# Layer 0's attention in one order laid out on durations, with the products with V of two key blocks together

## The diff under test

The order of the items comes from a list scheduler: it keeps when each engine and buffer is free, by a duration for each item, and has TensorE take next whatever can begin first. The products with V of two key blocks are allowed only once both blocks are ready. The last key/value head takes its second half of the queries first. The scores go through four banks, where narrow ones (the first half) take one and wide ones two. The rows of minima go to q's stack in one transfer a unit, where there were eight; q's stack is laid out by halves, and each group's q is loaded in six transfers where there were three. The load of q for the third head now comes behind the first unit's minima, and the load of Wo behind the third's. The diff, cut to its core:

```diff
-                        load_stack(sp, q_first, q_scr, 0, GH, (0, 1, 0), stacked)
+                        for i in range(2):
+                            load_stack(sp, q_first[:, i, :, :], q_scr[:, :, i * HALF:(i + 1) * HALF], 0, GH, (0, 1, 0), stacked)
...
+UNITS0 = [(g, h) for g in range(KV) for h in ((0, 1) if g < KV - 1 else (1, 0))]
+RING0, PT0, LEAD0 = 3, 5, 3
...
+def layer0_order():
...
+    HOP, CHANGE = 70, 90
+    free = {"PE": 0.0, "ACT": 0.0, "DVE": 0.0, "POOL": 0.0}
+    order = {"PE": [], "ACT": [], "DVE": [], "POOL": []}
+    done = {}
+    def run(engine, item, ready, cost):
+        start = max(free[engine], ready)
+        free[engine] = start + cost
+        done[item] = start + cost + HOP
+        order[engine].append((start, item))
+    s_todo = [("S", u, qb, j) for u, (g, h) in enumerate(UNITS0) for qb in range(4 * h, 4 * h + 4) for j in range(GH)]
+    m_todo = [("M", u) for u in range(2 * KV)]
+    t_todo = [("T", u, kb, j) for u, (g, h) in enumerate(UNITS0) for kb in range(4 * h + 4) for j in range(GH)]
+    v_todo = [("PV", u, kb) for u, (g, h) in enumerate(UNITS0) for kb in range(4 * h + 4)]
+    c_todo = [("C", u) for u in range(2 * KV)]
+    s_home, s_after = score_banks()
+    ring_free, pt_free, landed = [0.0] * RING0, [0.0] * PT0, {}
+    n_s, n_ring, n_quad, n_pv, pv_free = 0, 0, 0, 0, 0.0
+    while c_todo:
+        able = []
+        if s_todo and (s_todo[0][1] < LEAD0 or ("T", s_todo[0][1] - LEAD0, 0, 0) in done):
+            before, g = s_after[n_s], UNITS0[s_todo[0][1]][0]
+            at = done["EXP", 2 * g - 5, 7, GH - 1] + 9000 if g > 2 else 0.0
+            able.append((max(at, done["MAX", before] if before is not None else 0.0), free["DVE"], s_todo[0]))
+        if m_todo and ("P", m_todo[0][1]) in done:
+            able.append((max(done["P", m_todo[0][1]], ring_free[n_ring % RING0]), free["ACT"] - 600, m_todo[0]))
+        if t_todo and t_todo[0][1] in landed and (t_todo[0][3] or pt_free[n_quad % PT0] is not None):
+            able.append((max(landed[t_todo[0][1]], ring_free[n_ring % RING0]), free["ACT"], t_todo[0]))
+        if v_todo:
+            _, u, kb = it = v_todo[0]
+            full = lambda kb: done.get(("D", u, kb) if kb // 4 == UNITS0[u][1] else ("EXP", u, kb, GH - 1))
+            at = full(kb if kb % 2 else kb + 1)
+            if at is not None:
+                able.append((max(at, pv_free if kb == 0 else 0.0), free["ACT"] + 600, it))
+        if ("E", c_todo[0][1]) in done:
+            able.append((max(done["E", c_todo[0][1]], ring_free[n_ring % RING0]), free["ACT"] + 300, c_todo[0]))
+        start = min(max(at, free["PE"]) for at, _, _ in able)
+        ready, _, it = min((e for e in able if e[0] <= start + 30), key=lambda e: e[1])
+        u = it[1]
+        h = UNITS0[u][1]
+        if it[0] == "S":
+            s_todo.pop(0)
+            w = (it[2] + 1) * P
+            run("PE", it, ready, w / 2.4 + 25 * -(-w // HALF))
+            run("DVE", ("MAX", n_s), done[it], 1.05 * w + 231)
+            if not s_todo or s_todo[0][1] != u:
+                run("POOL", ("P", u), done["MAX", n_s], 480)
+            n_s += 1
+        elif it[0] == "M":
+            m_todo.pop(0)
+            run("PE", it, ready, 120)
+            run("ACT", it, done[it], 260)
+            ring_free[n_ring % RING0] = done[it]
+            landed[u] = done[it] + 3000
+            n_ring += 1
+        elif it[0] == "T":
+            t_todo.pop(0)
+            kb, j = it[2:]
+            w = width0(h, kb)
+            run("PE", it, ready, w / 2.4 + 25)
+            run("ACT", ("EXP", u, kb, j), max(done[it], 0.0 if j else pt_free[n_quad % PT0]), 0.825 * w + 176)
+            ring_free[n_ring % RING0] = done["EXP", u, kb, j]
+            n_ring += 1
+            if j == GH - 1:
+                pt_free[n_quad % PT0] = None
+                n_quad += 1
+                if kb // 4 == h:
+                    run("POOL", ("D", u, kb), done["EXP", u, kb, j], 640)
+        elif it[0] == "PV":
+            v_todo.pop(0)
+            kb = it[2]
+            run("PE", it, ready, width0(h, kb) / 0.6 + 60 + CHANGE)
+            pt_free[n_pv % PT0] = done[it]
+            n_pv += 1
+            if kb == 4 * h + 3:
+                run("ACT", ("E", u), done[it], 590)
+                pv_free = done["E", u]
+        else:
+            c_todo.pop(0)
+            run("PE", it, ready, 300)
+            run("ACT", it, done[it], 600)
+            ring_free[n_ring % RING0] = done[it]
+            n_ring += 1
+            run("DVE", ("R", u), done[it], 260)
+            run("POOL", ("N", u), done["R", u], 620)
+    flat = lambda engine: [it for _, it in sorted(order[engine], key=lambda e: e[0])]
+    pe = flat("PE")
+    ring = {it: r for r, it in enumerate(it for it in pe if it[0] in ("M", "T", "C"))}
+    act = [("T", *it[1:]) if it[0] == "EXP" else it for it in flat("ACT")]
+    tiles = [it for it in pe if it[0] == "S"]
+    dve = [tiles[it[1]] if it[0] == "MAX" else it for it in flat("DVE")]
+    return pe, act, dve, flat("POOL"), ring
+def score_banks():
+    home, after, users, at = [], [], [None] * 4, 0
+    for g, h in UNITS0:
+        for n in range(4 * GH):
+            at += at % 2 if h else 0
+            home.append((at % 4, h + 1))
+            mine = [at % 4 + i for i in range(h + 1)]
+            after.append(max((users[b] for b in mine if users[b] is not None), default=None))
+            for b in mine:
+                users[b] = len(home) - 1
+            at = (at + h + 1) % 4
+    return home, after
+def width0(h, kb):
+    return HALF - P * (kb % 4) if kb // 4 == h else HALF
...
+    last_kb = lambda u: 4 * UNITS0[u][1] + 3
+    s_home, s_after = score_banks()
+
+    def score_bank(n, c0, c1):
+        bank = s_home[n][0]
+        return core.slots[bank // 2][:, bank % 2 * HALF + c0:bank % 2 * HALF + c1]
+
 
...
-        q_stack = [q_first] + [sb(f"q_stack{i}", [P, GH, T], F32R) for i in range(1, QBUFS)]
+        q_stack = [q_first] + [sb(f"q_stack{i}", [P, 2, GH, HALF], F32R) for i in range(1, QBUFS)]
         pt = [sb(f"pt{i}", [P, GH, HALF]) for i in range(PT)]
-        junk = [sb(f"junk{i}", [P, T]) for i in range(2)]
-        low = [sb(f"low{i}", [P, GH, 4]) for i in range(3)]
+        junk = sb("junk", [P, 2 * T])
+        low = [sb(f"low{i}", [P, GH, 4]) for i in range(LEAD0 + 1)]
         mm = [sb(f"mm{i}", [P, P]) for i in range(2)]
...
-                    load_stack(sp, buf, q_scr, g * GH, (g + 1) * GH, (0, 1, 0), sem)
+                    for h in range(2):
+                        load_stack(sp, buf[:, h, :, :], q_scr[:, :, h * HALF:(h + 1) * HALF], g * GH, (g + 1) * GH, (0, 1, 0), sem)
                     if g >= QBUFS:
-                        sp.dma_start(buf[DIMS:DIMS + 2, :, :].bitcast(F32),
-                                     buf[DIMS + 2:DIMS + 4, :, :].bitcast(F32)).then_inc(sem, 16)
-
-                for g in range(1, QBUFS):
-                    sp.wait_ge(zeros_set, g)
-                    load_q(g)
-                sp.dma_start(wo_raw[:, :, :], wo.rearrange("(k p) n -> p k n", p=P)).then_inc(wo_loaded, 16)
+                        sp.dma_start(buf[DIMS:DIMS + 2, :, :, :].bitcast(F32),
+                                     buf[DIMS + 2:DIMS + 4, :, :, :].bitcast(F32)).then_inc(sem, 16)
+
+                sp.wait_ge(zeros_set, 1)
+                load_q(1)
                 for u in range(UNITS):
-                    g, h = u // 2, u % 2
+                    g, h = UNITS0[u]
                     sp.wait_ge(ring_free, ring["M", u] + 1)
-                    for j in range(GH):
-                        for part in range(2):
-                            row = DIMS + part
-                            r = (2 * j + part) * 4
-                            sp.dma_start(q_stack[g % QBUFS][row:row + 1, j, h * HALF:(h + 1) * HALF].bitcast(F32)
-                                         .rearrange("p (b n) -> p b n", n=P),
-                                         mrow[u % 2][r:r + 4, :].bitcast(F32)).then_inc(m_landed[u % 2], 16)
+                    sp.dma_start(q_stack[g % QBUFS][DIMS:DIMS + 2, h, :, :].bitcast(F32).rearrange("s j (b n) -> s (j b) n", n=P),
+                                 mrow[u % 2][:, :].bitcast(F32)).then_inc(m_landed[u % 2], 16)
+                    if u == 0:
+                        sp.wait_ge(zeros_set, 2)
+                        load_q(2)
+                    if u == 2:
+                        sp.dma_start(wo_raw[:, :, :], wo.rearrange("(k p) n -> p k n", p=P)).then_inc(wo_loaded, 16)
...
-                        parts = mm[u % 2][:, 0:8 * GH].rearrange("p (j s b) -> p j s b", s=2, b=4)
-                        pool.tensor_copy(parts[:, :, 0, :].bitcast(F32R), low[u % 3][:, :, :]).then_inc(m_hi, 1)
+                        parts = mm[u % 2][:, 0:8 * GH].rearrange("p (s j b) -> p s j b", s=2, b=4)
+                        pool.tensor_copy(parts[:, 0, :, :].bitcast(F32R), low[u % (LEAD0 + 1)][:, :, :]).then_inc(m_hi, 1)
```

(66 more changed lines are left out.)

## The computation

```python
q = (resid @ Wq).reshape(B, T, N_HEADS, D_HEAD).transpose(0, 2, 1, 3)      # T 1024, 32 heads of 16
k = (resid @ Wk).reshape(B, T, N_KV_HEADS, D_HEAD).transpose(0, 2, 1, 3)   # 8 heads
v = (resid @ Wv).reshape(B, T, N_KV_HEADS, D_HEAD).transpose(0, 2, 1, 3)
q = q * cos + _rotate_half(q) * sin
k = k * cos + _rotate_half(k) * sin
qg = q.reshape(B, N_KV_HEADS, GROUP, T, D_HEAD)                            # GROUP 4
att = jnp.einsum('bhgqd,bhkd->bhgqk', qg, k) / math.sqrt(D_HEAD)
att = jnp.where(causal, att, -jnp.inf)
probs = jax.nn.softmax(att, axis=-1)
ctx = jnp.einsum('bhgqk,bhkd->bhgqd', probs, v)
out = ctx.reshape(B, N_HEADS, T, D_HEAD).transpose(0, 2, 1, 3).reshape(B, T, D_MODEL) @ Wo
```

## The kernel as it stood

| | |
|---|---|
| median of 3 runs | 1977.3 us (1975.05 to 1977.9) |
| profiled execution, its own time | 1976.33 us |
| span of its profile | 1974.6 us |
| mean granted TensorE clock | 0.945 |
| TensorE, VectorE, ScalarE, GpSimd busy | 87%, 54%, 40%, 32% of the span |

### Profiler output for the unedited kernel

How to read it: one execution, slowest core, us unless ns; L and a number is a source line. 1 busy time by engine, 2 the same in 40 slices (tenths; PEclk the granted TensorE clock), 3 DMA queues, 4 the chain that set the end, 5 groups by cost and what they waited for, 6 DMA issues and landing times. The chain is left out here.

```text
span 1974.6 us, 28147 instructions
## 1 busy us (share of the span) xinstructions
PE 1718.1 (87%) x8961; PEld 1333.1 (68%) x8961; DVE 1069.6 (54%) x2265; ACT 794.8 (40%) x1735; POOL 637.0 (32%) x617
## 2 busy tenths in 40 slices
PE   5969999981899976899999999999999999999775
PEld 4735555460677755787877877777878778778553
DVE  3466767518455554554555544545555555455644
ACT  3126666643222212544434533444444345344331
POOL 3022221204233322443433533442533334323311
PEclk9969999995899987999999999999999999999978
DMA  3631121003111022010000000000010000000122
GB/s 108 144 65 19 18 36 18 2 0 120 48 38 43 12 66 74 5 28 28 10 18 27 22 5 27 22 16 16 21 32 6 21 27 22 16 0 11 59 60 85
DMA packets 67976, 68.92 MB, mean 35 GB/s; under 512 B 10135, under 2 KB 46619, under 8 KB 67868
## 3 DMA queue, kind: packets, MB, share of 16 engines
q1 hardware_dynamic: 67882, 67.87, 12.8%
HBM read 53.80 MB, written 13.63 MB: 34 GB/s over the span
## 5 line engine op out<-in xcount | busy, mean ns | idle before, releaser
L988 POOL TENSOR_TENSOR a_probs<-a_probs,a_rinv 128x128 f32<-128x128 f32 (+7 forms) x256 | 285.9, 1149 | 635.9 <-DVE a_rinv L1179 635.9
L1197 DVE TENSOR_TENSOR a_pt_l<-bank,a_pt_h 128x256 fp32r<-128x256 f32 (+1 forms) x448 | 222.7, 499 | 415.1 <-ACT a_pt_h L1100 405.6
L1100 ACT ACTIVATE a_pt_h<-bank 128x256 fp32r<-128x256 f32 (+1 forms) x448 | 199.3, 445 | 570.7 <-PE bank L1338 570.3
L624 DVE CUSTOM_DVE_ANT_0 a_junk<-slot,mask 128x128 f32<-128x128 f32 (+7 forms) x256 | 187.1, 754 | 84.2 <-PE slot L651 82.8
L1142 DVE CUSTOM_DVE_ANT_0 a_probs<-slot,mask 128x1024 f32<-128x1024 f32 (+7 forms) x256 | 193.0, 754 | 65.1 <-PE slot L246 60.0
L1338 PE MATMUL bank<-ident,a_probs 128*128 128x128 f32 x1152 | 201.8, 275 | 12.9 <-DVE a_pt_l L1197 7.3
L599 ACT ACTIVATE a_pt<-bank 128x512 f32<-128x512 f32 (+3 forms) x384 | 170.0, 492 | 98.2 <-PE bank L678 95.2
L1062 ACT ACTIVATE a_probs<-a_probs,a_low 128x1024 f32<-128x1024 f32 (+7 forms) x256 | 197.5, 774 | 25.9 <-DVE a_low L1142 25.0
L246 PE MATMUL bank<-a_pt_h,a_vh 128*128 128x256 f32 (+1 forms) x448 | 178.7, 399 | 15.6 <-DVE a_vl L1135 15.6
L1338 PEld LDWEIGHTS bank<-ident,a_probs 128*128 128x128 f32 x1152 | 143.2, 141 | 43.4 <-DVE a_pt_l L1197 10.3
L246 PE MATMUL slot<-a_kh,a_qh 128*128 128x512 f32 (+3 forms) x384 | 139.1, 362 | 37.3 <-DVE a_ql L1135 14.0
(11 more groups left out here) (252 smaller groups left out, 3707.5 us busy)
## 6 DMA issues: line engine op xcount, KB each, us to landing
wq_raw<-in_L_attn_w_q SPq DMA_DIRECT2D x32, 256.0 KB
a_wo_raw<-in_L_attn_w_o SPq DMA_DIRECT2D x32, 256.0 KB
x_after<-acc SPq DMA_DIRECT2D x6, 1024.0 KB
s_x_in<-x_after SPq DMA_DIRECT2D x6, 1024.0 KB, 5.8
f_raw<-in_L_ffn_qweight_gu SPq DMA_DIRECT2D x80, 64.0 KB, 2.1
a_q_stack<-q_parts SPq DMA_DIRECT2D x15, 256.0 KB
f_raw<-in_L_ffn_qweight_down SPq DMA_DIRECT2D x10, 256.0 KB, 3.2
q_first<-q_parts SPq DMA_DIRECT2D x9, 256.0 KB, 6.0
```

The costliest lines, as they stand in the source:

```text
L624: dve.tensor_tensor_reduce(junk[n % 2][:, 0:w], core.slots[n % 2][:, 0:w], mask[:, T - w:T], 1.0, 3e38, ALU.add, ALU.min, low[u % 3][:, j, ...
L988: pool.tensor_tensor(block_of(u, b), block_of(u, b), rinv[:, u % NB, b:b + 1].to_broadcast([P, width(u, b)]), ALU.mult).then_inc(norm_done, 1)
L1100: act.activation(pt_h[:, n % 4, c:HALF], tbank[n % 2][:, c:HALF], ACT.Copy).then_inc(pt_hi, 1)
L1197: dve.tensor_tensor(pt_l[:, n % 4, c:HALF], tbank[n % 2][:, c:HALF], pt_h[:, n % 4, c:HALF].bitcast(F32), ALU.subtract).then_inc(pt_lo, 1)
```

## On the chip

Change in run time: -1.8%.

| | before | after |
|---|---|---|
| median | 1976.74 us | 1940.61 us (1939.51 to 1941.9) |
| profiled execution, its own span | 1974.6 us | 1937.7 us |
| mean granted TensorE clock | 0.945 | 0.949 |

The ratio is 0.9818, 95% interval 0.9801 to 0.9835: 36.1 us faster, against 34 forecast.

What follows compares the result with a forecast made beforehand. The prediction took layer 0's attention to be bound by no single engine but by three in-order streams holding each other up; 6 + 8 + 20 = 34 us off 1977.3 gave 1943 us, range 1925 to 1964.

Steps and rivals of the forecast that it cites:

- What bounds the stage: Layer 0's attention, 98.5 to 411.5 us: no engine is the limit by itself; three in-order streams hold each other up.
- some 50 us to stalls: Layer 0's attention, first product behind the minima to the end: 285 us against an estimated 230 of TensorE's work.
- Start: 6 us back: Start of layer 0's attention: one transfer replaces eight small ones, for which TensorE stands 6.46 us; 6 us back.
- the moved q loads: Start of layer 0's attention: its gain could be lost to later q loads, part of the case for 1985 us.
- Tail: 8 us back: End of layer 0's attention: short unit last for the last group shrinks the 30 us tail by perhaps 8.
- Middle: 20 us back: The 255 us of layer 0's attention: four score banks and paired products with V cut stalls by about 20 us.
- the lead of three units: Middle of layer 0's attention: narrow scores run three units ahead instead of under three; part of the 20 us.
- fewer changes of operand kind by pairs: Middle of layer 0's attention: pairs of products with V halve changes between operand kinds; part of the 20 us.
- Strongest way to the other side: Layer 0's attention: order laid out on durations and hops the chip does not keep; 1985 us; slower by over 0.2%: 0.08.
- paired buffers: Layer 0's attention: paired products hold buffers while ScalarE waits; about 0.3 us more at each of 48 pairs.

## Looking back

### Why the prediction was right, and where its reasons were not

The main cause is the order of the items, and it needs no more score banks. With two places for the scores and one transfer of minima in both kernels, the lists laid out by the list scheduler took 1941.1 us and those of the old formula 1964.6: 23.5 of the 36.1 us. The gains overlap, though. With four banks in both the order was worth 10.8 us, and the four banks were worth 13.2 us under the old order and 0.5 under the new one. The one transfer is second: with the old order and two places, it brought the kernel from 1976.5 to 1964.6 us, together with the new layout of q and the new place of the loads of q and Wo.

Three stretches are told apart below: the start, from the last part of q to the first T product; the middle, to the last minimum; and the tail, until the last normalized block is turned.

*What bounds the stage: no engine, but in-order lists that hold each other up.* Held. The same products, minima and exponentials ran in 233.4 us of middle instead of 255.4, and ScalarE's idle time ahead of wide exponentials fell from 59.7 to 33.9 us. The prediction put some 50 us to stalls, from an estimated 230 us of TensorE's work against 285; with middle and tail now 261.5 us, about 30 are left by the same estimate.

*Start: 6 us back for one transfer in place of eight.* The size came out, and its reason only in part. From the issue to the first T product 9.91 us became 4.09. But with eight transfers in the changed kernel it took 6.18 us, and 7.16 where the scheduler reckoned with them: one transfer in place of eight is worth 2.1 to 3.1 us there. The other 2.8 to 3.7 us were gone without it. The traces point to the loads of q and Wo, which stood ahead of the minima in the queue: before, the DMA engines were busy 0.99 of the time from 120 to 124 us, and with eight transfers in the changed kernel 0.16 from 112 to 116 us. No run put the loads back alone, so this cause is read from the traces and not shown. The prediction named the moved q loads only as a danger. The start gave 10.2 us in all. The 4.3 beyond were not in the sum; 3.1 of them went when the scores were put back into two places (16.25 us from the last part of q to the issue, against 13.11 with four banks and 17.44 before), since with four banks VectorE's 16 narrow minima of the first unit no longer wait for TensorE's next scores.

*Tail: 8 us back, as the short unit goes last.* Mis-sized: 3.7 us (31.8 to 28.1). The tail was 30.1 us already with the old order, two places and one transfer, where TensorE no longer waited 1.5 us for minima; that leaves 2 us for the new lists. The last group's order was never tried alone, and the tail also depends on how much was left for it: with two places it was 24.9 us at almost the same total.

*Middle: 20 us back.* Measured 22.0. This is the step whose reasons failed, so that its size is luck: the prediction gave the gain to four banks, the lead of three units and fewer changes of operand kind by pairs, and named the new order only as a danger. Without four banks the kernel took 1941.1 us (0.5 more), and without pairs 1939.1 (ratio 0.981 against 0.9818, not apart). The pairs hardly exist: in TensorE's list 87 of the 96 products with V stand alone with the rule, and 82 without it. The banks are worth 13.2 us only with the old order, so their gain and that of the scheduler overlap; adding them would have counted most of it twice. The lead of three units was left in every kernel tried, so what it is worth by itself stays open.

*Strongest way to the other side: an order laid out on times that the chip doesn't keep.* It did not happen to this kernel, but it is real. With eight transfers behind a scheduler that reckons 3 us for their landing, TensorE stood 22.5 us for minima and the kernel took 1962.9 us; with 7 us in the scheduler and the same transfers it took 1946.8. So with this order the one transfer pays 22.3 us, of which only 1.9 lie in the start, and 6.2 us where the schedule knows of the eight: it makes true the time that the order is built on. The prediction looked for this cost in paired buffers, where no run shows it. Its 1985 us do not come out of its terms either: 48 pairs at 0.3 us are 14.4 us, which gives 1991.7 with every gain lost and 1983.7 with the tail's 8 us kept.

In one of those stalls TensorE ran at the upper level (1.00, 2.4 GHz), stood 2.52 us for the minima, and then was granted 0.50 (1.2 GHz) for 2 us and 0.72 on average for the next 2. The Trainium skill (TensorE: Matmul & The Clock Gate, "HAM oscillation — how this bites in real kernels") tells of a kernel in which waits of some 3 to 5 us for transfers leave each next piece of matmul work cold. The trace agrees in part, and at shorter waits: with eight transfers behind that scheduler, the clock fell to 0.50 in or behind four of the middle's eight waits (4.95, 2.04, 2.34 and 2.52 us) and stayed at 1.00 behind the other four (2.04, 1.22, 2.07 and 2.16 us).

The Trainium skill (DMA: Bandwidth & Descriptors, "Anatomy of one DMA — SWDGE (gpsimd) path") says of transfers issued by GpSimd that they have a fixed part of about 2 us, mostly the confirmation that the last byte has landed. The transfers here are issued by SyncE, and no run separates such a part. What the traces show is 4.09 us from the issue of one transfer of 16 KB to the product that waited for it (3.01 in the kernel without the rule on pairs), and 6.18 us for the same bytes in eight.

### What to carry to other kernels

Where engines that feed each other take their work in order and all have idle time (here VectorE was busy 69% of the middle before and ScalarE 64%), lay out all lists by one schedule that knows durations and buffers before adding buffers: here the schedule gave 23.5 us with the old buffers, and more banks gave 0.5 on top of it; banks alone gave 13.2. Measure the latencies that such a schedule assumes, transfers first, and read the trace for an engine that waits at the same item of each unit; a landing time of 3 us in place of 7, with eight transfers a unit, cost 16 us. Look at what stands in the queue ahead of a small urgent transfer, and not only at how many pieces it has. A rule in a scheduler ("take these two together") should be checked in the list that it makes: this one left 87 of 96 products alone.

### What the runs showed that was not expected

A wait of 2.5 us can cost more than itself, but does not always: behind one of them the granted clock stood at 0.50 from 275 to 277 us and at 0.72 from 277 to 279, and the weight load that took 0.19 us before took 0.33 there; behind a wait of 2.04 us that ended at 241.77 us it stayed at 1.00. In the kernel with eight transfers the mean clock of the middle was 0.95 against 0.98, with 19.4 us of waits for minima in eight places. Against the changed kernel the middle had 18.4 us more of these waits and was 20.5 us longer, so most of the cost is the waits themselves.

Eight transfers of 2 KB were put into the queue in 5.0 us and one of 16 KB in 0.61, and ScalarE's copy was followed by the first T product after 6.5 us and 3.7 us. In the kernel before most of this latency was hidden in the steady state (after the first unit eight waits with 4.8 us together, six of them of 0.2 to 0.4 us), because the old formula put T products later. One transfer with the new layout and place of the loads therefore gave 11.9 us under the old order, more than half of it (6.7) at the start.
